# A recurrent scan on one core: the loop also runs the last two slots, with another order of the work on three engines

**Trace summary.** One profiled execution on the slowest core, in us unless ns is written; L12 is line 12 of the kernel. 1 busy time (PEld: TensorE's weight loads), 2 busy tenths in 40 slices (PEclk: granted clock), 3 DMA queues, 4 the chain that ended last, 5 costly groups with the idle time before them and its releaser, 6 DMA issues. The chain is left out here.

```text
span 1444.1 us, 68005 instructions
## 1 busy us (share of the span) xinstructions
PE 1206.3 (84%) x29360; PEld 898.9 (62%) x29360; DVE 1031.0 (71%) x2860; ACT 547.2 (38%) x1037; POOL 130.4 (9%) x97
## 2 busy tenths in 40 slices
PE   4393789888888888888888664999999999999994
PEld 2132577777777777777776542566667676766663
DVE  2315688999999999899999546444858486865656
ACT  1232444655565655465655200232332322222220
POOL 6500000000000000000000033311202020200000
PEclk9585688999999999899999655599999899999998
DMA  5020132233223332332233271101010110000000
GB/s 111 12 84 22 42 132 96 100 131 131 103 93 131 131 115 87 124 131 88 108 131 131 74 197 33 33 0 34 1 44 2 44 33 11 11 1 12 1 11 23
DMA packets 82714, 101.02 MB, mean 70 GB/s; under 512 B 11288, under 2 KB 61593, under 8 KB 82649
## 3 DMA queue, kind: packets, MB, share of 16 engines
q1 hardware_dynamic: 81082, 97.83, 20.0%
q0 software_dynamic: 1568, 2.36, 0.7%
HBM read 21.23 MB, written 12.88 MB: 24 GB/s over the span
## 5 line engine op out<-in xcount | busy, mean ns | idle before, releaser
L1543 PEld LDWEIGHTS out_bank<-up,Z 128*128 128x128 f32 x1024 | 169.2, 190 | 28.6 <-issue 26.9
L1543 PE MATMUL out_bank<-up,Z 128*128 128x192 f32 x1024 | 176.8, 326 | 1.3 <-DVE acc L1777 1.3
L1617 ACT ACTIVATE Z<-out_bank 128x512 f32<-128x512 f32 x128 | 75.7, 597 | 245.0 <-PE out_bank L1531 244.8
L1530 PE MATMUL out_bank<-H2TA,downA 128*128 128x512 f32 x256 | 134.8, 608 | 0.1
L1531 PE MATMUL out_bank<-H2TB,downB 65*128 65x512 f32 x256 | 132.7, 599 | 0.0
L1777 DVE SCALAR_TENSOR_TENSOR acc<-out_bank,gates,acc 128x192 f32<-128x192 f32 x224 | 80.7, 411 | 70.1 <-PE out_bank L1543 66.3
L719 PE MATMUL scan_psum<-QT,W_old 32*64 32x32 f32 x3072 | 68.9, 240 | 38.1 <-DVE st L990 31.7
L719 PEld LDWEIGHTS scan_psum<-QT,W_old 32*64 32x64 f32 x3072 | 65.6, 145 | 45.3 <-issue 45.3
L814 ACT ACTIVATE G2bd<-G2v,own_quarter 128x192 f32<-128x192 f32 x128 | 47.7, 443 | 116.8 <-DVE G2v L1109 116.8
L1531 PEld LDWEIGHTS out_bank<-H2TB,downB 65*128 65x128 f32 x256 | 49.2, 192 | 63.1 <-issue 63.1
L1777 DVE SCALAR_TENSOR_TENSOR acc<-out_bank,gates,h 128x192 f32<-128x192 f32 x32 | 11.9, 412 | 93.2 <-PE out_bank L1543 93.2
(11 more groups left out here) (256 smaller groups left out, 2662.0 us busy)
## 6 DMA issues: line engine op xcount, KB each, us to landing
W_held<-W_new SPq DMA_DIRECT2D x64, 384.0 KB, 3.2
W_old<-W_held SPq DMA_DIRECT2D x64, 384.0 KB, 3.0
X2T_kept<-X2Tr SPq DMA_DIRECT2D x32, 384.0 KB, 2.7
q<-Qs SPq DMA_DIRECT2D x32, 96.0 KB, 1.6
G_kept<-G2v SPq DMA_DIRECT2D x32, 96.0 KB, 2.7
attn<-scan_out SPq DMA_DIRECT2D x32, 96.0 KB, 2.3
O<-attn SPq DMA_DIRECT2D x8, 384.0 KB, 3.6
Qr<-q SPq DMA_DIRECT2D x8, 384.0 KB, 4.3
```

The lines of the kernel that those rows point to most:

```text
L1530: nc.tensor.matmul(o, downA[:, w], H2TA[x.par][:], start=True, stop=False)
L1543: q = nc.tensor.matmul(o, Z[:, c % 4, j * P:(j + 1) * P], up[:, c, :], start=(d == 0), stop=(d == 1))
L1617: nc.scalar.activation(Z[:, c % 4, :], z_bank(c)[:, :], ACT.Gelu).then_inc(act_done, 1)
```

**Starting point.**

| what | value |
|---|---|
| time, median of 3 (1435.43 to 1445.39) | 1444.77 us |
| profiled execution: its own time | 1445.93 us |
| profiled execution: span | 1444.1 us |
| busy over the span: PE, PEld, DVE, ACT, POOL | 84%, 62%, 71%, 38%, 9% |
| 240 to 720 us, inside the scan: DVE busy in its three stretches of 160 us | 148.23, 149.61, 146.07 us |
| the same: PE busy | 138.37, 138.35, 137.16 us |
| the same: granted TensorE clock | 0.98, 0.99, 0.96 |
| 800 to 830 us, the written-out end of the scan: granted clock | 0.61 |

**Task.**

```python
def step(carry, xs):
    W1s, b1s, W2s, b2s = carry
    XQm, XKm, XVm, etam = xs
    X1 = XKm
    Z1 = X1 @ W1s + b1s
    X2 = gelu_tanh(Z1)
    Z2 = X2 @ W2s + b2s
    gZ2 = ln_l2_bwd(Z2, XVm - XKm, lnw, lnb)
    gZ1 = gZ2 @ jnp.swapaxes(W2s, -1, -2) * gelu_bwd(Z1)
    Attn1 = tril * (XQm @ jnp.swapaxes(X1, -1, -2))
    b1_bar = b1s - eta_tril @ gZ1
    Z1_bar = XQm @ W1s - etam * Attn1 @ gZ1 + b1_bar
    X2_bar = gelu_tanh(Z1_bar)
    Attn2 = tril * (X2_bar @ jnp.swapaxes(X2, -1, -2))
    b2_bar = b2s - eta_tril @ gZ2
    Z2_bar = X2_bar @ W2s - etam * Attn2 @ gZ2 + b2_bar
    W1_last = W1s - jnp.swapaxes(last_eta * X1, -1, -2) @ gZ1
    b1_last = b1s - jnp.sum(last_eta * gZ1, -2, keepdims=True)
    W2_last = W2s - jnp.swapaxes(last_eta * X2, -1, -2) @ gZ2
    b2_last = b2s - jnp.sum(last_eta * gZ2, -2, keepdims=True)
    out = XQm + layer_norm(Z2_bar, lnw, lnb)
    return (W1_last, b1_last, W2_last, b2_last), out
```

**Change tried.** The loop now runs slots 2 to 33, so the last two slots do all parts of a slot, on inputs and outputs that nobody reads (the learning rates get a column block of zeros for it). TensorE's loop is opened by `eng.Fori` without the argument that fixes at which place of a fetch block its first instruction lies. The lists of the three engines get another order: on TensorE `m1` goes ahead of `projA` and `z2b` ahead of `m2`; on ScalarE `dgh` goes ahead of `XbT`, and the `Kw` steps ahead of `Kb`, `Te` and `Kc`; on VectorE `arg` goes ahead of `w`, `q` ahead of the root chain, `QT`, `b1u` and `M1T` earlier, and `M2T`, `KT` and `dg` later. The two projections write to banks 2 and 3 in place of 0 and 1. The bodies of ScalarE and VectorE follow their lists.

```diff
@@ -358,7 +358,7 @@
 NQ = NH // 2
 SPARE = 3
 NSLOT = NU + 2
-PE_JOBS = ["W2T", "w2", "gx", "z2", "G1tr", "z1b", "X2tr", "w1", "projA", "attn", "m1", "projB", "m2", "b2s", "z2b", "z1"]
+PE_JOBS = ["W2T", "w2", "gx", "z2", "G1tr", "z1b", "X2tr", "w1", "m1", "projA", "attn", "projB", "z2b", "m2", "b2s", "z1"]
 BANKS = {"gx": (0, 1),
          "z1b": (0, 1, 2, 3),
          "w2": (2, 3),
@@ -373,8 +373,8 @@
          "z2": (6, 7),
          "w1": (6, 7),
          "attn": (6, 7),
-         "projA": (0,),
-         "projB": (1,)}
+         "projA": (2,),
+         "projB": (3,)}
 READER = {"gx": ("dve", "G1T"),
          "z1b": ("dve", "xb"),
          "w2": ("dve", "W2u"),
@@ -383,21 +383,22 @@
          "X2tr": ("act", "X2e"),
          "G1tr": ("act", "G1e"),
          "z2b": ("dve", "o1"),
-         "m2": ("dve", "b2u"),
-         "b2s": ("dve", "b2u"),
+         "m2": ("dve", "o2"),
+         "b2s": ("dve", "o2"),
          "m1": ("dve", "M1T"),
          "z2": ("dve", "z1f"),
          "w1": ("dve", "W1u"),
          "attn": ("dve", "M2T"),
-         "projA": ("act", "Te"),
+         "projA": ("act", "Kc"),
          "projB": ("act", "Qb1")}
 READ_IN_NEXT_SLOT = ("z1",)
-ACT_STEPS = ["sq", "X2T", "W2Te", "tanh", "zz", "G1e", "X2e", "XbT", "dgh", "Kb0", "Kb1", "Kc", "Kw0", "Kw1", "Kw2", "Kw3",
-             "Te", "Qc", "Qb0", "Qb1", "Gb0", "Gb1", "Gb2", "Gb3"]
+ACT_STEPS = ["sq", "X2T", "W2Te", "tanh", "zz", "G1e", "X2e", "dgh", "XbT", "Kw0", "Kw1", "Kw2", "Kw3", "Kb0", "Kb1", "Te",
+             "Kc", "Qc", "Qb0", "Qb1", "Gb0", "Gb1", "Gb2", "Gb3"]
 ROOT = rsqrt_steps("r_")
-DVE_STEPS = ["x", "GT", "w", "arg", "G1T", "z0f", "z1f", "W2u", "var", ROOT[0], ROOT[1], ROOT[2], "b1s", ROOT[3], "q",
-             ROOT[4], ROOT[5], ROOT[6], ROOT[7], "xb", ROOT[8], "b1l", ROOT[9], ROOT[10], "W1u", "QT", ROOT[11], "dg", "xh",
-             "M2T", "u", "g", "M1T", "lrr", "p", "KT", "s2", "qx", "s1", "b1u", "g1", "o0", "g2", "o1", "G2", "o2", "b2u"]
+DVE_STEPS = ["x", "GT", "arg", "w", "G1T", "z0f", "z1f", "W2u", "var", "q", ROOT[0], ROOT[1], ROOT[2], ROOT[3], "b1s",
+             ROOT[4], ROOT[5], "QT", ROOT[6], "xb", ROOT[7], "b1l", ROOT[8], "b1u", ROOT[9], ROOT[10], "W1u", ROOT[11],
+             "M1T", "xh", "u", "lrr", "g", "M2T", "p", "s1", "s2", "g1", "qx", "KT", "o0", "g2", "o1", "G2", "dg", "b2u",
+             "o2"]
 STEPS = {"pe": PE_JOBS, "act": ACT_STEPS, "dve": DVE_STEPS}
 
 
@@ -464,21 +465,17 @@
 
     for c in range(2):
         body(Slot(0, c))
-    with eng.Fori(0, (NU - 2) // 2) as i:
+    with eng.Fori(0, NU // 2) as i:
         body(Slot(i, 2))
         body(Slot(i, 3))
-    for c in range(NU, NSLOT):
-        body(Slot(0, c))
 
 
 def one_by_one(nc, eng, body):
 
     for c in range(2):
         body(Slot(0, c))
-    with nc.Fori(0, NU - 2, engines=bass.OrderedEngineSet([eng.engine]), head_slot={eng.engine: 0}) as i:
+    with eng.Fori(0, NU) as i:
         body(Slot(i, 2, 1))
-    for c in range(NU, NSLOT):
-        body(Slot(0, c))
 
 
 def scan(nc, A, hT, attn, q_dram, LR, ident, C, later):
...
@@ -626,13 +623,13 @@
 
                 slots(sp, body)
                 for par in range(2):
-                    sp.wait_ge(q_stored[par], 16 * (NU // 2))
+                    sp.wait_ge(q_stored[par], 16 * (NSLOT // 2))
                     sp.wait_ge(out_stored[par], 16 * (NU // 2 + 1))
-                sp.wait_ge(h_loaded, 32 * (NU + 1))
+                sp.wait_ge(h_loaded, 32 * (NSLOT + 1))
                 for moved in (W1_kept, W1_back, W2_kept, W2_back):
                     sp.wait_ge(moved, 16 * (NU + 1))
                 for copied in (X2T_copied, G2_copied):
-                    sp.wait_ge(copied, 16 * NU)
+                    sp.wait_ge(copied, 16 * (NU + 1))
 
             @block.tensor
             def _(pe):
@@ -640,7 +637,7 @@
 
                     need = {"dve": [dve] if dve else [], "act": [act] if act else []}
                     for (engine, name), back in earlier_readers(job):
-                        if (engine, name) != ("dve", "b2u") or job != "b2s":
+                        if (job, engine, name) not in (("b2s", "dve", "o2"), ("w1", "dve", "none")) or back:
                             need[engine].append((name, back))
                     for engine, steps in need.items():
                         steps = [n for n in steps if s.c >= n[1]]
@@ -793,13 +790,13 @@
                     run(s, s.back, z1b, "z1b")
                     run(s, s.front, X2tr, "X2tr")
                     run(s, s.back, w1, "w1")
+                    run(s, s.front, m1, "m1")
                     run(s, s.prep, projA, "projA")
                     run(s, s.back, attn_, "attn")
-                    run(s, s.front, m1, "m1")
                     run(s, s.prep, projB, "projB")
+                    run(s, s.back, z2b, "z2b")
                     run(s, s.back, m2, "m2")
                     run(s, s.back, b2s_, "b2s")
-                    run(s, s.back, z2b, "z2b")
                     run(s, s.prep, z1, "z1")
 
                 pe.wait_ge(consts_loaded, n_consts)
...
@@ -1232,6 +1229,7 @@
                     for p in range(PAIRS):
                         state(V.tensor_copy(b1s[k][:].rearrange("r (p q two) -> r p q two", p=PAIRS, q=NQ)[:, p],
                                             bcast(b1_small[:], 2, 2)))
+                state(V.memset(LR[:, NU * NH:], 0.0))
                 state(V.tensor_tensor(lnw2[:], lnw[:], lnw[:], ALU.mult))
                 for t, n in ((WqkvA, P), (WqkvB, WB)):
                     make(V.tensor_tensor(t[0:n, 2 * W:], t[0:n, W:2 * W], t[0:n, 2 * W:], ALU.subtract))
```

More of the change, by code:

```diff
@@ L343, in _ @@
                 dve.wait_ge(filled, J_LR + 1)
-                nc.vector.tensor_scalar(LR[:], bank[J_LR % NBANK][:, 0:NU * NH], float(D), float(D),
+                nc.vector.tensor_scalar(LR[:, 0:NU * NH], bank[J_LR % NBANK][:, 0:NU * NH], float(D), float(D),
                                         ALU.mult, ALU.add).then_inc(lr_steps, 1)
                 dve.wait_ge(lr_steps, 1)
-                nc.vector.reciprocal(LR[:], LR[:]).then_inc(lr_steps, 1)
+                nc.vector.reciprocal(LR[:, 0:NU * NH], LR[:, 0:NU * NH]).then_inc(lr_steps, 1)
                 dve.wait_ge(lr_steps, 2)
@@ L528, in scan @@
         done = {"pe": pe_done, "act": act_done, "dve": dve_done}
-        N_STATE = 35
+        N_STATE = 36
         def at(s, engine, name, back=0):
@@ L918, in body @@
                     run(s, s.front, X2e, "X2e")
+                    run(s, s.front, dgh, "dgh")
                     run(s, s.back, XbT_, "XbT")
[L920 to L923, removed]
                     run(s, s.front, Kw(0), "Kw0")
@@ L927, in body @@
                     run(s, s.front, Kw(3), "Kw3")
+                    run(s, s.prep, Kb(0), "Kb0")
+                    run(s, s.prep, Kb(1), "Kb1")
                     run(s, s.prep, Te, "Te")
+                    run(s, s.prep, Kc, "Kc")
                     run(s, s.prep, Qc, "Qc")
@@ L1151, in body @@
                     run(s, s.back, GT_, "GT")
+                    run(s, s.front, arg_, "arg")
                     run(s, s.front, w, "w")
-                    run(s, s.front, arg_, "arg")
                     run(s, s.back, G1T_, "G1T")
@@ L1158, in body @@
                     run(s, s.front, var, "var")
+                    run(s, s.front, q, "q")
                     run(s, s.front, root(0), ROOT[0])
@@ L1161, in body @@
                     run(s, s.front, root(2), ROOT[2])
+                    run(s, s.front, root(3), ROOT[3])
                     run(s, s.back, b1s_, "b1s")
-                    run(s, s.front, root(3), ROOT[3])
-                    run(s, s.front, q, "q")
                     run(s, s.front, root(4), ROOT[4])
                     run(s, s.front, root(5), ROOT[5])
+                    run(s, s.front, QT_, "QT")
                     run(s, s.front, root(6), ROOT[6])
+                    run(s, s.back, xb_, "xb")
                     run(s, s.front, root(7), ROOT[7])
-                    run(s, s.back, xb_, "xb")
+                    run(s, s.back, b1l, "b1l")
                     run(s, s.front, root(8), ROOT[8])
-                    run(s, s.back, b1l, "b1l")
+                    run(s, s.back, b1u, "b1u")
                     run(s, s.front, root(9), ROOT[9])
@@ L1174, in body @@
                     run(s, s.back, W1u, "W1u")
-                    run(s, s.front, QT_, "QT")
                     run(s, s.front, root(11), ROOT[11])
-                    run(s, s.front, dg_, "dg")
+                    run(s, s.front, M1T_, "M1T")
                     run(s, s.front, xh_, "xh")
+                    run(s, s.front, u_, "u")
+                    run(s, s.front, lrr, "lrr")
+                    run(s, s.front, g_, "g")
                     run(s, s.back, M2T_, "M2T")
[L1180 to L1183, removed]
                     run(s, s.front, p_, "p")
+                    run(s, s.front, s1, "s1")
+                    run(s, s.front, s2, "s2")
```

(7 more changed lines are left out.)

**After the run.** Slower: a run takes 5.2% more time than it did.

The changed kernel takes 1531.83 us, the median of 6 executions (1509.39 to 1587.67); the kernel before took 1445.08 us, the median of 6 (1435.43 to 1454.88). The ratio is 1.0516, with a 95% interval of 1.0426 to 1.0606: slower by 5%.

What follows compares the result with a forecast made beforehand. The prediction took VectorE's own work and order to set the slot's pace. It summed 1444.8 - 14 (order) - 13 (last two slots) + 3 (leaving the loop) to about 1420 us, range 1402 to 1444.

Steps and rivals of the forecast that it cites:

- the strongest way to the other side: TensorE's loop without its fixed first place: code stalls of some 2 us in each of 32 iterations, about 1480 us; slower by over 1%: 0.13.
- The order of the steps: In the steady scan, the reordered engine lists cut the slot period by about 0.45 us, 14 us over some 32 slots.
- the wait ahead of `o_half`: VectorE's 0.65 us wait (about 0.47 in the other slot parity) should go, with `z2b` ahead of `m2` and `b2s` on TensorE.
- ahead of `M2T`: On VectorE, about half a microsecond of new waiting for `attn`, since `m1` moves ahead of `attn` on TensorE.
- The end of the scan: The last two slots, run as loop slots, take 40.7 us in place of 53.98 us: 13.3 us less.
- leaving the loop at the end: Leaving the loop once, at its end, gives about 3 us back.
- The banks of the projections: The projections' other banks change no wait that the prediction could find; no time was counted for them.

**Why the prediction was wrong.**

**The main cause.** The changed kernel is slower because TensorE's loop begins at another place of a fetch block, and its body reaches from there into one more block. Code comes to TensorE in packets of 16.4 KB, blocks of about 256 instructions, and the body has about 1725. With the argument that fixes its first place, as in the kernel before, it began at place 0 and lay in seven blocks. Without it, it began near place 76 and reached some nine instructions into an eighth (both estimated from where TensorE stopped). In nine of 32 turns of the profiled execution TensorE then stood still for 5.6 to 5.9 us at the loop's turn and 4 to 6 us more inside the body while nine packets of code came in, and such a slot took about 34 us instead of 20.3 us. The nine took 310 us where undisturbed slots would have taken 182 us, 128 us more. The other slots came out 7 us shorter, the end of the scan gave back 8 us, the rest took between 3 and 4 us more, and the spans differ by 116.2 us. The profiled execution is one of the longer ones, 1562.37 us; at 14 us for a long slot the median of 1531.8 us would have about seven of them (an estimate). With only the place put back to 0 the kernel took 1434.2 us instead of 1531.8 us; with the place at 48, where the body still lies in seven blocks, 1433.4 us; with 96, where it reaches into the eighth, 1468 and 1506 us. And the kernel before, with its order and its written-out last slots, took 1593.3 us in one execution when it lost the fixed place alone (1440.9 us in another).

**The step that failed.** The prediction named this mechanism, as the strongest way to the other side, but put it at nothing in its sum and gave any loss of over 1% a chance of 0.13; it cost 128 us in the profiled execution. It could have been weighed better from the profile: the diff takes away the one argument that fixes the place; in 250 to 790 us the trace before has no transfer of code at all, so the loop ran from code already held; and its written-out last slots showed what loading costs, with 10 packets of code between 790 and 850 us and waits such as the 3.64 us ahead of `xb`. What the prediction had no number for was how near the body was to the limit. It also had the shape wrong: not 2 us in each of 32 turns, but nothing in most and about 14 us in some. The 14 us are more than the loading: the stops of the slot at 420 us add up to 11.1 us, and behind idle times the granted clock was at its lower level (0.50 of full speed over the first job, 0.78 over the slot, against 1.00 in an undisturbed slot).

**Why an eighth block matters: in part open.** Of ten executions with a body in eight blocks nine took 1468 us or more; with a body in seven blocks none took more than 1454.88 us, and none of the four traced kernels of that kind fetched code between 250 and 790 us. The Trainium skill, in "Runtime: NRT & Kernel Launch", section "Instruction fetch mechanics", says that TensorE's instruction memory has 128 KiB, that is 2048 instructions, and that it is refilled in blocks of 16 KiB, 256 instructions. By these figures eight blocks fill it (an estimate from the page), and a body that touches eight leaves no room for what is fetched behind the loop. The trace agrees on the block (70 packets, 1.15 MB: 16.4 KB each), and the runs are consistent with the count. That the block fetched behind the loop is what drives the first one out is an inference; each long slot fetched nine packets, one more than the body's eight blocks, but no run took it apart. The same section says that a taken branch forces a fetch when its target lies outside the current window of two pages; here the measurement decides, and a body of seven blocks ran from held code, with no packet in 540 us. Why only some turns and some executions are hit stays open.

**The order of the steps: wrong, by the whole of its 14 us.** The prediction took 0.45 us off each slot, because VectorE's own list seemed to be all that set the pace. It had two of the moves right: the wait ahead of `o_half`, 0.57 us a slot (13.1 us in 23 slots), went away, and one of about 0.46 us came ahead of `M2T`, which now waits for a later `attn`. VectorE also got ahead by about what was forecast: its `x` came 0.17 us after TensorE's first job of the slot instead of 0.60 us. But it waited that gain out again, 9.8 us in 19 slots, ahead of `z_half`. That step needs the job `z2`, `z2` needs ScalarE's `X2T`, and `X2T` waits for a copy that SyncE issues 4.15 us behind the store of `q`; the reordering left this chain as long as it was. The trace before shows that it was nearly as slow as VectorE: `X2T` already waited 13.6 us in 23 slots for that copy, and `z_half` began 0.19 us after `z2` ended. VectorE's waits in 480 us came to 27.8 us after 26.2 us. Two undisturbed slots in a row took 40.54 us after 40.57 us. The chain over SyncE is read from the traces; no run took it apart. With the place fixed, new order and old order took 1434.2 and 1429.9 us, with overlapping intervals.

**The end of the scan: right.** The prediction took 13.3 us off the last two slots and gave 3 us back for leaving the loop at the end. With the last two slots in the loop and nothing else changed they took 40.67 us instead of 53.98 us, 13.3 us less, and the way to the outputs 2.3 us more; that kernel ran in 0.9945 of the time before (0.9916 to 0.9974). With these two terms alone the prediction's sum gives about 1434 us, which is what the changed kernel took with the place put back; the prediction gave 1420 us.

**The banks of the projections: no wait came from them,** as the prediction had it; with the place fixed none of TensorE's waits between 240 and 720 us is for ScalarE's reads of the projections.

**What to carry to other kernels.**

Count the instructions of a long loop body on each engine, with its weight loads, and see whether a diff moves or unfixes where the loop begins; some nine instructions over a block's end cost 5% here. Look at the instruction queue inside the loop's stretch of the trace: no packets there means that the loop ran from held code, and packets together with over 5 us of idle time ahead of the loop's first job mean that it didn't. The profile put that idle time down to "issue" in the changed kernel, but to a VectorE step in most long turns of the kernel before without the fixed place, so go by the packets. And when a list is reordered to shorten one engine's slot, look for the chain that is nearly as slow: here a copy behind a store in SyncE's list left about 0.2 us to gain where 0.45 us was forecast.

**What the runs showed of the hardware.**

The same program, with a body in eight blocks, ran in 1440.87 us and in 1593.25 us: the stall is not decided by the program alone, and one fast execution says little about it. With the body in seven blocks, 17 executions of the new order lay between 1426.54 and 1439.56 us. A body that reached further into the eighth block did not stall more often: three turns at some 29 instructions, nine at some 9, in one profiled execution each.
